# A Mamba-and-experts kernel: float32r low parts formed in PSUM, rounding and residual on ScalarE, pieces respaced

## What was changed

Five things are done. VectorE's subtractions for the low parts of xnT, xn2T and B/C go: TensorE adds minus identity times the high part into the PSUM bank that still holds the full value, and ScalarE copies what is left. The convolution is worked in two pieces of 512 columns, not four of 256, and its sum with the bias stays in PSUM, where VectorE reads it. The rounding of the softplus, (e+1)-1, goes from VectorE to ScalarE. The residual x+xn goes from GpSimd to ScalarE, from x by another scale. The places of the pieces are set anew, and the load of the next x is issued ahead of the first C and gate loads of a sequence, which move from the end of one sequence's list to the beginning of the next one's.

```diff
-    AT = {"yT": 5, "m": 22, "glu": 33, "fin": 34, "xT": 7, "logits": 18, "conv0": 11, "conv1": 11, "conv2": 12,
-          "conv3": 12, "xdbl": 25, "dt": 29, "z0": 41, "z1": 43, "gT": 26}
-    AT_ACT = {"moe": 5, "xn": 6, "exp": 32, "ln": 34}
-    AT_DVE = {"yz": 4, "glu": 35, "fin": 37, "stats": 1, "xT": 9, "gates": 20, "xc": 16, "bc": 28,
-              "round": 35, "z0": 42, "z1": 44, "dt": 41}
-    AT_POOL = {"norm": 1, "chosen": 23, "rest": 35, "sum": 36, "residual": 36}
+    AT = {"yT": 5, "m": 10, "glu": 31, "fin": 34, "xT": 7, "logits": 19, "conv0": 13, "conv1": 16, "xdbl": 22,
+          "dt": 25, "z0": 40, "z1": 43, "gT": 28}
+    AT_ACT = {"xn": 4, "moe": 5, "exp": 28, "round": 29, "ln": 34, "residual": 40}
+    AT_DVE = {"yz": 4, "glu": 33, "fin": 36, "stats": 1, "gates": 22, "xc0": 16, "xc1": 19,
+              "z0": 41, "z1": 46, "dt": 44}
+    AT_POOL = {"norm": 1, "chosen": 24, "rest": 32, "sum": 36}
...
-            def residual(s):
-                pool.wait_ge(xn_ready, s.b + 1)
-                nc.gpsimd.tensor_tensor(xres[:, s.par], xt[:, s.par], xn[:], ALU.add).then_inc(xres_ready, 1)
...
+            def residual(s):
+                for j in range(T):
+                    last = nc.scalar.activation(xres[:, s.par, j], xt[:, s.par, j], ACT.Identity,
+                                                bias=shift[:, j:j + 1], scale=one_rstd[:, j:j + 1])
+                last.then_inc(xres_ready, 1)
...
             def front_xT(stage, now, s):
...
+                act.wait_ge(low_ready, 3 * s.b + 1)
+                to_sbuf(xnT[:, s.par, 1], ps[:, RING + k]).then_inc(emptied[k], 1)
+                act.wait_ge(low_ready, 3 * s.b + 2)
+                to_sbuf(xn2T[:, 1, TAPS - 1:], ps[:, RING + k2]).then_inc(emptied[k2], 1)
...
+                nc.scalar.activation(cth[:, part], ps[:, RING + k], ACT.Tanh, bias=cb_half[:, part:part + 1])
+                nc.scalar.activation(ps[:, RING + k], ps[:, RING + k], ACT.Identity,
+                                     bias=cb_half[:, part:part + 1]).then_inc(conv_ready, 1)
...
+                act.wait_ge(low_ready, 3 * s.b + 3)
+                to_sbuf(bc2[BC:2 * BC, s.par], ps[BC:2 * BC, RING + k]).then_inc(emptied[k], 1)
...
+            def front_round(s):
+                nc.scalar.drain()
+                nc.scalar.activation(drest[:], dexp[:], ACT.Copy, bias=1.0)
+                nc.scalar.drain()
+                nc.scalar.activation(drest[:], drest[:], ACT.Copy, bias=-1.0).then_inc(rounded_ready, 1)
...
-            def front_xT_low(stage, now, s):
-                dve.wait_ge(xnT_hi, s.b + 1)
-                k, _ = ring(stage, now, "xnT")
-                nc.vector.tensor_tensor(xnT[:, s.par, 1], ps[:, RING + k], xnT[:, s.par, 0],
-                                        ALU.subtract).then_inc(emptied[k], 1)
...
-                nc.vector.scalar_tensor_tensor(xc[:], cth[:], 1.0, cpre[:], ALU.add, ALU.mult).then_inc(xc_ready, 1)
+                nc.vector.scalar_tensor_tensor(xc[:, part], cth[:, part], 1.0, ps[:, RING + k], ALU.add,
+                                               ALU.mult).then_inc(emptied[k], 1)
...
-                nc.vector.tensor_tensor(bc2[BC:2 * BC, s.par], ps[BC:2 * BC, RING + k], bc2[BC:2 * BC, s.par],
-                                        ALU.subtract).then_inc(emptied[k], 1)
...
-                nc.vector.tensor_scalar(drest[:], dexp[:], 1.0, 1.0, ALU.add, ALU.subtract).then_inc(rounded_ready, 1)
...
+                pe.wait_ge(xnT_hi, s.b + 1)
+                nc.tensor.matmul(ps[:, RING + k], minus_id[:], xnT[:, s.par, 0], start=False, stop=True,
+                                 skip_group_check=True).then_inc(low_ready, 1)
+                pe.wait_ge(xn2T_full, s.b + 1)
+                nc.tensor.matmul(ps[:, RING + k], minus_id[:], xn2T[:, 0, TAPS - 1:], start=False, stop=True,
+                                 skip_group_check=True).then_inc(low_ready, 1)
...
+                pe.wait_ge(dtr_ready, s.b + 1)
+                nc.tensor.matmul(ps[0:STACK, RING + k], minus_id[0:STACK, 0:STACK], bc2[:, s.par], start=False,
+                                 stop=True, skip_group_check=True).then_inc(low_ready, 1)
```

More of the change, by code:

```diff
@@ L45, in mamba_moe @@
     TOP = 4
-    CONVS = 2 * H
+    CONVS = H
     GATE_LAG, Y_LAG, MOE_LAG = 1, 2, 2
@@ L71, in mamba_moe @@
     BACK = {"yT0", "yT1", "m", "g1", "g0", "fin0", "fin1"}
-    FRONT = ["xnT", "xn2T", "conv0", "conv1", "conv2", "conv3", "xdbl", "logits", "dt0", "dt1", "z0", "z1", "gT"]
+    FRONT = ["xnT", "xn2T", "conv0", "conv1", "xdbl", "logits", "dt0", "dt1", "z0", "z1", "gT"]
     ORDER = [j for i in range(N) for j in MISC[3 * i] + [f"S{i}"] + MISC[3 * i + 1] + MISC[3 * i + 2]]
@@ L136, in mamba_moe @@
         glb_half = sb("glb_half", [P, 2])
+        minus_id = sb("minus_id", [P, P], f32r)
         pick_2 = sb("pick_2", [P, BC])
@@ L143, in mamba_moe @@
         rstd = sb("rstd", [P, 2, T])
+        one_rstd = sb("one_rstd", [P, T])
         vtmp = sb("vtmp", [P, T])
@@ L153, in mamba_moe @@
         xn2T = sb("xn2T", [P, 2, TAPS - 1 + L], f32r)
-        cpre = drelu = sb("conv_then_relu", [P, H, L])
+        drelu = sb("relu", [P, H, L])
         cth = dln = sb("tanh_then_log", [P, H, L])
@@ L193, in mamba_moe @@
         w_in, ident_ready, halves_ready = sem("w_in"), sem("ident_ready"), sem("halves_ready")
+        minus_ready = sem("minus_ready")
         pads_ready, prep_pe = sem("pads_ready"), sem("prep_pe")
@@ L206, in mamba_moe @@
         scan_done, hc_ready, y_done, moe_done = sem("scan_done"), sem("hc_ready"), sem("y_done"), sem("moe_done")
-        exp_ready = sem("exp_ready")
         rounded_ready, rest_ready, sum_ready = sem("rounded_ready"), sem("rest_ready"), sem("sum_ready")
@@ L211, in mamba_moe @@
         mv_ready, rstd_ready, xn_ready, xres_ready = sem("mv_ready"), sem("rstd_ready"), sem("xn_ready"), sem("xres_ready")
-        gtop_ready, xc_ready, hi_ready, dtr_ready = sem("gtop_ready"), sem("xc_ready"), sem("hi_ready"), sem("dtr_ready")
+        gtop_ready, conv_ready, low_ready, dtr_ready = sem("gtop_ready"), sem("conv_ready"), sem("low_ready"), sem("dtr_ready")
         xn2T_full = sem("xn2T_full")
@@ L309, in body @@
                     load_x(after(s))
-                elif stage == "body":
-                    sp.wait_ge(xres_ready, s.b)
-                    load_x(after(s))
+                else:
+                    if stage == "body":
+                        sp.wait_ge(xres_ready, s.b)
+                        load_x(after(s))
+                    sp.wait_ge(hc_ready, s.b * N - 2)
+                    load_c(s, 0)
+                    sp.wait_ge(g_stored, 16 * s.b + 16)
+                    sp.wait_ge(hg_ready, s.b * N - 2)
+                    load_g(s, 0)
                 for k in range(N // 2):
@@ L320, in body @@
                             store_out(stage, s, before(s))
-                        if stage == "last":
-                            break
+                        break
                     if stage != "first" or k >= 1:
                         sp.wait_ge(hc_ready, s.b * N + 2 * k)
[L325 to L330, removed]
+                    load_c(s, k + 1)
                     if stage != "first" or k >= 1:
                         sp.wait_ge(hg_ready, s.b * N + 2 * k)
[L333 to L336, removed]
+                    load_g(s, k + 1)
             walk(sp, body)
@@ L357, in norm_scales @@
                 pool.wait_ge(mv_ready, s.b + 1)
+                if s is not first_seq:
+                    pool.wait_ge(xres_ready, s.b)
                 nc.gpsimd.tensor_tensor(vtmp[:], mv[:, :, 1], eps[:], ALU.add)
@@ L364, in norm_scales @@
                 nc.gpsimd.tensor_tensor(vtmp[:], mv[:, :, 1], rstd[:, 0], ALU.mult)
+                nc.gpsimd.tensor_tensor(one_rstd[:], rstd[:, 0], ones[:, 0:T], ALU.add)
                 nc.gpsimd.drain()
@@ L406, in _ @@
             norm_scales(first_seq)
-            residual(first_seq)
             chosen(first_seq)
@@ L422, in pieces @@
                         softplus_sum(after(s))
[L423 to L426, removed]
             def body(stage, s):
@@ L475, in front_xT @@
                 to_sbuf(xnT[:, s.par, 0], ps[:, RING + k]).then_inc(xnT_hi, 1)
-                k = wait_filled(act, stage, now, "xn2T")
-                nc.scalar.activation(xn2T[:, 0, TAPS - 1:], ps[:, RING + k], ACT.Identity, bias=lnb[:, 0:1],
+                k2 = wait_filled(act, stage, now, "xn2T")
+                nc.scalar.activation(xn2T[:, 0, TAPS - 1:], ps[:, RING + k2], ACT.Identity, bias=lnb[:, 0:1],
                                      scale=lng[:, 0:1])
-                nc.scalar.activation(ps[:, RING + k], ps[:, RING + k], ACT.Identity, bias=lnb[:, 0:1],
+                nc.scalar.activation(ps[:, RING + k2], ps[:, RING + k2], ACT.Identity, bias=lnb[:, 0:1],
                                      scale=lng[:, 0:1]).then_inc(xn2T_full, 1)
+                act.wait_ge(low_ready, 3 * s.b + 1)
```

(77 more changed lines are left out.)

## The program it belongs to

```python
xn = layernorm(x)                              # x: 16 x 512 x 128
# Mamba
xn2 = layernorm(xn) * ln_g + ln_b
xp, z = split(xn2 @ in_proj_w.T)               # 256 channels each
xc = silu(causal_conv4(xp) + conv_b)
dt, Bm, Cm = split(xc @ x_proj_w.T)            # 8, 16, 16
dt = softplus(dt @ dt_proj_w.T + dt_proj_b)
h_t = exp(dt_t * A) * h_(t-1) + dt_t * xc_t * Bm_t     # 16 states for each channel
y = sum_n(h * Cm) + xc * D
m = gelu((y * silu(z)) @ out_proj_w.T)
g = m @ glu_w.T + glu_b
mamba = g[:, :128] * sigmoid(g[:, 128:]) + xn
# experts
gates = top4(sigmoid(xn @ expert_sel.T))
moe = sum_e(gates_e * relu(xn @ keys_e) @ values_e)
out = x + mamba + moe
```

## Where the time went without the edit

| What | Value |
|---|---|
| time, median of 3 runs | 1336.51 us (1332.68 to 1339.31) |
| the profiled execution's own time | 1344.92 us |
| its span in the profile | 1342.9 us |
| busy VectorE (DVE) | 1182.3 us (88%) |
| busy TensorE matmul (PE) | 1136.3 us (85%) |
| busy GpSimd (POOL) | 1102.9 us (82%) |
| busy ScalarE (ACT) | 859.7 us (64%) |
| mean granted TensorE clock | 0.939 |
| chain that ended last, by engine | DVE 47%, PE 17%, issue 16%, DVEq 8%, ACT 6% |

### One profiled run, no edit

How to read it: one execution, slowest core, us unless ns; L and a number is a source line. 1 busy time by engine, 2 the same in 40 slices (tenths; PEclk the granted TensorE clock), 3 DMA queues, 4 the chain that set the end, 5 groups by cost and what they waited for, 6 DMA issues and landing times.

```text
span 1342.9 us, 19074 instructions
## 1 busy us (share of the span) xinstructions
PE 1136.3 (85%) x5715; PEld 795.3 (59%) x5715; DVE 1182.3 (88%) x1100; ACT 859.7 (64%) x1436; POOL 1102.9 (82%) x713
## 2 busy tenths in 40 slices
PE   6496988979889798898969889797897979889887
PEld 4364755657566575756647566564755657566554
DVE  5498898998989889898998989989898998989994
ACT  4555675757667566675757767566675757767563
POOL 1579897888988979788887988989888888988895
PEclk9698998989999898998999999899998989999899
DMA  4333343432433324334433343334334343343341
GB/s 97 94 98 117 103 115 103 129 110 94 127 110 112 116 88 127 97 110 124 126 111 94 104 127 116 96 107 130 96 110 125 111 124 96 104 125 113 109 142 47
DMA packets 78297, 147.20 MB, mean 110 GB/s; under 512 B 9466, under 2 KB 27842, under 8 KB 78274
## 3 DMA queue, kind: packets, MB, share of 16 engines
q1 hardware_dynamic: 78274, 146.92, 36.7%
HBM read 141.12 MB, written 5.77 MB: 109 GB/s over the span
## 4 chain that ended last, share of the span: by engine, by line
DVE 47%; PE 17%; issue 16%; DVEq 8%; ACT 6%; DMA 3%; POOL 2%; SPq 1%; ACTq 0%; POOLq 0%
DVE h L856 26%; DVE ps L847 7%; DVE ps L850 6%; DVEq L730 5%; PE ps L871 5%; PE ps L884 3%; DMA xt<-in_L_attn_x_dram 3%; DVE rest_then_yz L723 3%; PE ps L1003 2%; PE ps L929 2%; PE ps L1012 2%; POOL hg L395 1%; DVEq L688 1%; DVE dtu L731 1%; ACT xn L470 1%
## 5 line engine op out<-in xcount | busy, mean ns | idle before, releaser
L448 POOL TENSOR_TENSOR hC<-h,Cs 128x1024 f32<-128x1024 f32 x256 | 608.6, 2377 | 153.4 <-DVE h L856 128.3
L856 DVE TENSOR_TENSOR_SCAN h<-dA,ps 128x1024 f32<-128x1024 f32 x256 | 584.6, 2284 | 24.7 <-issue 0.2
L595 ACT ACTIVATE dA<-dt,a_neg 128x511 f32<-128x511 f32 x512 | 340.4, 715 | 84.1 <-DVE h L856 83.7
L395 POOL TENSOR_TENSOR hg<-relu_s,Gs 128x512 f32<-128x512 f32 x256 | 353.5, 1381 | 9.2 <-PE ps L1003 6.6
L1003 PE MATMUL ps<-hg,val_sb 128*128 128x512 f32 x512 | 285.7, 642 | 21.2 <-POOL hg L395 21.2
L871 PE MATMUL ps<-ident,hC 128*128 128x128 f32 x2062 | 285.2, 284 | 14.0 <-POOL hC L448 7.1
L871 PEld LDWEIGHTS ps<-ident,hC 128*128 128x128 f32 x2062 | 251.0, 146 | 61.1 <-issue 29.5
L884 PE MATMUL ps<-xnT,key_t 128*128 128x512 f32 x768 | 258.8, 448 | 7.1 <-DVE outb L752 7.1
L1012 PE MATMUL ps<-bc,pick_b 96*128 96x512 f32 x256 | 155.4, 607 | 101.4 <-DVE h L856 101.2
L647 ACT ACTIVATE relu_s<-ps 128x512 f32<-128x512 f32 x256 | 152.0, 594 | 130.8 <-PE ps L884 129.6
L1012 PEld LDWEIGHTS ps<-bc,pick_b 96*128 96x128 f32 x256 | 49.9, 195 | 221.6 <-DVE h L856 191.6
(11 more groups left out here) (111 smaller groups left out, 1218.1 us busy)
## 6 DMA issues: line engine op xcount, KB each, us to landing
Cs<-c_rows SPq DMA_DIRECT2D x128, 512.0 KB, 3.9
Gs<-g_rows SPq DMA_DIRECT2D x256, 256.0 KB, 4.1
xt<-in_L_attn_x_dram SPq DMA_DIRECT2D x16, 256.0 KB, 4.2
out_dram<-outb SPq DMA_DIRECT2D x16, 256.0 KB, 3.8
g_rows<-gT SPq DMA_DIRECT2D x16, 64.0 KB, 5.0
c_rows<-rows SPq DMA_DIRECT2D x16, 32.0 KB, 1.6
hC<-in_L_attn_in_proj_w_dram SPq DMA_DIRECT2D x1, 256.0 KB, 3.0
hC<-n_L_attn_out_proj_w_dram SPq DMA_DIRECT2D x1, 128.0 KB
```

What stands on the lines that cost most here:

```text
L395: nc.gpsimd.tensor_tensor(hg[:, i % 2], relu_s[:, i % 4], Gs[:, i // 2 % 2, i % 2], ALU.mult).then_inc(hg_ready, 1)
L448: nc.gpsimd.tensor_tensor(hC[:, i % 4], h[:, i % 2], c_row, ALU.mult).then_inc(hc_ready, 1)
L595: last = nc.scalar.activation(dA[:, i % 2, hh, 1:L], dt[:, s.par, hh, 1:L], ACT.Exp, scale=a_neg[:, hh, i:i + 1])
L856: nc.vector.tensor_tensor_scan(h[:, i % 2].rearrange("p h t -> p (h t)"), dA[:, i % 2].rearrange("p h t -> p (h t)"), ps[:, low:low + 2].r ...
```

## Expected

The prediction took VectorE to bound the kernel where the change acts. Savings of 148.6 us there would give about 1188 us; a little under half, 66 us, was counted as won, giving 1270 us, range 1232 to 1318 us.

## Measured

The kernel now needs 2.3% more time.

The kernel after takes 1367.57 us (median of 4 runs, 1364.47 to 1370.75) against 1337.91 us before in the same comparison: a ratio of 1.0226, 95% interval 1.0182 to 1.0269. It is slower by 2.3%. The profiled execution spans 1367.6 us at a mean granted TensorE clock of 0.961 (0.939 before), so the clock is no part of the loss: it was higher.

What follows compares the result with a forecast made beforehand.

Steps and rivals of the forecast that it cites:

- VectorE bounds the kernel where the change acts: VectorE busy 88% of the span, leading the chain of waits with 47%; its scan ends 128.3 us of GpSimd's idling.
- The sum of what goes off VectorE: Rounding, low parts and the convolution's end take 148.6 us off VectorE; about 1188 us if nothing else held the steps.
- 21.3 us were forecast: End of the convolution on VectorE: two operations from PSUM, priced like the sz group at 21.3 us, so 16.6 us go.
- a little under half of the sum: Over the whole kernel, 66 us of the 148.6 us were counted as won, as GpSimd and TensorE come close to full.
- ScalarE's 64%: ScalarE, 64% busy, was said to hold about 6 us of added work a sequence.
- bursts beside the dA: ScalarE's added work was said to come in bursts beside the dA that the next scan needs; no separate size given.
- The way to the other side: TensorE stands still at transposes and projection until ScalarE copies the high part: 5 us a sequence, 1350 us; slower chance 0.09.
- the forecast 0.3 to 0.6 us each: TensorE gets 48 added matmuls of 512 columns, estimated at 0.3 to 0.6 us each, at most 28 us.
- the 36.3 us that the prediction took off VectorE: The softplus rounding leaving VectorE was to save 36.3 us of work, and 3.0 us of idling with it.

## Looking back

### Why the prediction was wrong

The forecast was 1270 us, in 1232 to 1318 us; the kernel took 1367.57 us against 1337.91 us, slower by 2.3%.

**The main cause** is that the work taken off VectorE was handed to TensorE and ScalarE where they must answer each other in their own order, and TensorE's queue had no slack there. Two parts of the change do it, of about the same size. With the low parts put back on VectorE alone the kernel took 1341.96 us and the ratio to the kernel before fell from 1.0226 to 0.9991; with the rounding put back alone it took 1340.01 us, 0.9976; with both put back 1315.28 us, 0.9799. So the low parts cost 2.35 points (25.6 us), the rounding 2.5 (27.6 us), both together 4.3 (52.3 us), and the rest of the change gains 2.0%. What of that rest gains it (convolution from PSUM, residual on ScalarE, new places, order of the loads) wasn't separated.

**That VectorE bounds the kernel where the change acts was the step that failed.** It rested on VectorE's 88% busy time, its lead in the chain and GpSimd's waits for the scan. But TensorE, at 85%, was just as full there: in a stretch of 45.8 us in the middle of a sequence it waited 2.0 us, with VectorE busy for 41.2 us. Busy time off one of two full engines brings only what the other leaves. The runs show it three times over. VectorE's work fell by 120.6 us and its idling rose by 145.3 us. Moving the end of the convolution (xc), or the end of the GLU (m2), behind the scan on VectorE left the time where it was (1366.28 and 1365.88 us; the ratios, 1.0177 and 1.0175, overlap in their intervals with 1.0226), because the waits turned up at the scan, the output or GpSimd. And with low parts and rounding both put back, VectorE works 56.3 us more than in the kernel after, and the kernel is 52.3 us shorter.

**The sum of what goes off VectorE was about right and didn't matter.** 148.6 us were forecast to go, 86.0 us of it busy time and 62.6 us idling. The busy time went almost to the number (the end of the convolution fell from 37.9 to 22.0 us, where 21.3 us were forecast). The idling came back elsewhere: 85.6 us before xc and 82.3 us before m2, where there had been 0.3 and 8.3 us. That a little under half of the sum would be won, 66 us, had no row under it.

**That ScalarE's 64% can hold the added work was wrong in kind.** It took on 4.6 us a sequence (859.7 to 934.0 us), less than the 6 us forecast. But the two passes of the rounding, 1.06 us each, stand ahead of an exp for the scan (dA) and of the relu of step 10 in ScalarE's order. TensorE waited for the PSUM bank which that relu empties, 2.31 us in the sequence read and 32.3 us over the run, and VectorE behind it at m2. With the rounding put back on VectorE this wait of TensorE was gone (1.1 us of idling over the run is left there). The prediction named bursts beside the dA, and gave them no price of their own. The Trainium skill, "Perfetto Trace Analysis", section Optimizing Scalar/DVE Operations, says that offloading some work to ScalarE may make sense if VectorE is saturated. For the rounding it did not: VectorE was busy 88%, and the move cost 2.5 points.

**The way to the other side was seen, and given too small a chance.** The prediction named TensorE standing still at the transposes and the projection until ScalarE has copied the high part, with a chance of 0.09 for a slower kernel. In the sequence read these waits are 1.18 and 1.29 us (18.2 and 20.6 us over the run), and the three products add 1.5 us of work (24.2 us over the run, inside the forecast 0.3 to 0.6 us each; 48 at 0.6 us would be 28.8 us, not 28). With the subtractions moved one place later, behind an expert product, and the same work on every engine, the ratio fell from 1.0226 to 1.0084, so most of this loss is the standing still. Its price was put at 5 us a sequence, 80 us, which gives 1350 us only when the 66 us won are set against it, not beyond them; measured, the low parts cost 1.6 us a sequence. The second such wait, behind the rounding, was not seen; it cost 27.6 us more, and the rest of the change gained only 2.0%.

### What to carry to other kernels

Before taking work off the busiest engine, measure the waits of the second busiest in that very stretch; if it has hardly any (here 2.0 of 45.8 us), work moved into its queue is likely to cost what it saves. On an engine that runs in order, price a moved piece by what stands behind it at that place, not by the engine's free share. Where a producer must wait for another engine's answer, put independent work between the question and the wait: here that gave back 1.4 points with no work taken off any engine. And look at why an operation is long before moving it to another engine: another place on its own engine can shorten it, as the rounding below shows.

### What the runs showed of the hardware that was not expected

VectorE's dt, 128x1024 with both sources in SBUF, took 2820 ns on average before and 1246 ns after, with the same operands. The two timelines show what stood beside it. Before, VectorE's dt and GpSimd beside it:

```profile
603.21 2.98 DVE L729 TENSOR_TENSOR dt<-tanh_then_log,rest_then_yz 128x1024 f32<-128x1024 f32 x1
```

```profile
602.75 2.36 POOL L448 TENSOR_TENSOR hC<-h,Cs 128x1024 f32<-128x1024 f32 x1
605.07 2.27 POOL L395 TENSOR_TENSOR hg<-relu_s,Gs 128x512 f32<-128x512 f32 x1
```

After, where dt begins as GpSimd has ended and waits for dtu:

```profile
621.38 1.20 DVE L724 TENSOR_TENSOR dt<-tanh_then_log,rest_then_yz 128x1024 f32<-128x1024 f32 x1
```

```profile
620.10 1.25 POOL L392 TENSOR_TENSOR hg<-relu_s,Gs 128x512 f32<-128x512 f32 x1
624.14 2.35 POOL L440 TENSOR_TENSOR hC<-h,Cs 128x1024 f32<-128x1024 f32 x1 [2.79 <-DVE dtu L726]
```

Begun 0.46 us into a GpSimd operation, dt ended 1.08 us after that operation did; begun with GpSimd idle it took 1.20 us in all. The hg that came meanwhile took 2.27 us before and 1.25 us after. The Trainium skill, "SBUF — State Buffer", section Who interferes with whom, says that a VectorE instruction with two SBUF inputs contends with a GpSimd instruction that reads SBUF, and that the order of issue decides which of two contending instructions is blocked. The trace agrees, with the 2.98 and 1.20 us above. This took 38.8 us off VectorE over the run (dt 45.1 to 19.9, dtu 33.2 to 19.6), which the prediction hadn't counted, in a kernel that got slower.

The rounding shows a like difference. Its 2268 ns on average before fell to 678 ns when it was put back on VectorE, behind the scan of step 10:

```profile
L715 DVE TENSOR_SCALAR rest_then_yz<-dexp 128x1024 f32<-128x1024 f32 x16 | 10.8, 678 | 4.0 <-ACT dexp L529 4.0
```

In a sequence of the kernel before it began 0.41 us into a GpSimd operation and ended 0.54 us after that one; put back, it began 0.12 us before the end of one. So of the 36.3 us that the prediction took off VectorE by handing the rounding to ScalarE, 25.5 us went in that kernel with the rounding still on VectorE. No run moved it there in the kernel before, so what this alone would gain is open.
